# Routing cut into short stages, another split of its batches, a written-out end of the order, and later key chunks

**Profiler page.** How to read it: one execution, slowest core, us unless ns; L and a number is a source line. 1 busy time by engine, 2 the same in 40 slices (tenths; PEclk the granted TensorE clock), 3 DMA queues, 4 the chain that set the end, 5 groups by cost and what they waited for, 6 DMA issues and landing times.

```text
span 798.8 us, 20635 instructions
## 1 busy us (share of the span) xinstructions
PE 662.6 (83%) x8166; PEld 502.5 (63%) x8166; DVE 585.7 (73%) x1639; ACT 408.7 (51%) x1172; POOL 207.4 (26%) x212
## 2 busy tenths in 40 slices
PE   5767999999999698998652967889898999989973
PEld 3345777777777476777531965666666666666641
DVE  1346888888888889896746475788888887888743
ACT  3656666666666355664210222465555555565532
POOL 5211233333333311423425042222222222222100
PEclk9969999999999889999955896999999999999975
DMA  9666534445444424450022110000000001100000
GB/s 356 241 198 212 180 124 156 158 164 176 158 159 156 155 57 160 145 213 12 25 86 68 36 39 14 10 12 11 12 12 12 16 12 16 14 12 12 5 5 7
DMA packets 48255, 72.18 MB, mean 90 GB/s; under 512 B 2832, under 2 KB 43280, under 8 KB 45472
## 3 DMA queue, kind: packets, MB, share of 16 engines
q1 hardware_dynamic: 45120, 61.80, 23.0%
q0 software_dynamic: 2320, 5.18, 3.0%
q10 hardware_dynamic: 720, 3.88, 1.2%
HBM read 32.38 MB, written 38.47 MB: 89 GB/s over the span
## 4 chain that ended last, share of the span: by engine, by line
PE 48%; DVE 30%; issue 12%; ACT 6%; DMA 2%; POOL 0%; SPq 0%; DVEq 0%; POOLq 0%; ACTq 0%
PE bank L490 40%; PE bank L542 4%; DVE sc L1172 3%; PE bank L625 3%; DVE nmxa L1176 2%; DVE k L1506 2%; DVE scol L1548 1%; ACT kbd L1094 1%; ACT kbd L1095 1%; DVE q L1226 1%; DVE nmb L1231 1%; DVE k L1484 1%; DVE q L1575 1%; DMA xT_ld<-xT 1%; DVE y_d L1522 1%
## 5 line engine op out<-in xcount | busy, mean ns | idle before, releaser
L431 POOL TENSOR_TENSOR early<-early,recb 128x616 f32<-128x616 f32 x32 | 38.9, 1216 | 212.1 <-DVE recb L1262 212.1
L951 ACT ACTIVATE sc<-sc,nmxa 128x128 f32<-128x128 f32 x256 | 78.1, 389 | 9.6 <-DVE nmxa L1176 9.6
L1506 DVE TENSOR_TENSOR k<-bank,k_sb 128x512 f32<-128x512 f32 x64 | 41.1, 684 | 30.7 <-PE bank L490 20.1
L1172 DVE TENSOR_TENSOR sc<-bank,rel 128x512 f32<-128x512 f32 x64 | 41.1, 683 | 19.1 <-PE bank L490 19.1
L490 PE MATMUL bank<-k,xdT 128*128 128x512 f32 x96 | 49.1, 651 | 0.0
L1184 DVE COPY pTa<-bank 128x512 f32<-128x512 f32 x32 | 21.9, 691 | 33.7 <-PE bank L542 33.6
L490 PE MATMUL bank<-pTb,v 77*32 77x128 f32 x1024 | 37.3, 284 | 10.8 <-DVE pTb L1269 4.9
L408 POOL TENSOR_TENSOR rext<-rext,ones 128x1008 f32<-128x1008 f32 x16 | 29.9, 1868 | 60.3 <-ACT rext L936 60.3
L467 POOL TENSOR_TENSOR oTb<-x_all,row_sb 128x128 f32<-128x128 f32 x16 | 7.6, 478 | 142.9 <-DVE pTa L1527 135.5
L936 ACT ACTIVATE rext<-bank 128x512 f32<-128x512 f32 x64 | 34.8, 608 | 18.1 <-PE bank L490 18.1
L490 PE MATMUL bank<-kbd 32*128 32x256 f32 x256 | 38.1, 417 | 5.3 <-DVE kbd L1500 4.6
(11 more groups left out here) (269 smaller groups left out, 1812.6 us busy)
## 6 DMA issues: line engine op xcount, KB each, us to landing
rel_dram<-rext SPq DMA_DIRECT2D x16, 2040.0 KB, 7.1
rel<-rel_dram SPq DMA_DIRECT2D x16, 960.0 KB, 5.6
rext<-w_up SPq DMA_DIRECT2D x1, 1792.0 KB, 8.3
rel<-w_down SPq DMA_DIRECT2D x1, 1792.0 KB, 8.8
wb<-w_b ACTq DMA_DIRECT2D x1, 1604.0 KB, 16.7
xT_ld<-xT SPq DMA_DIRECT2D x16, 64.0 KB, 7.0
x_all<-x ACTq DMA_DIRECT2D x1, 1024.0 KB, 11.8
rel<-rel_dram SPq DMA_DIRECT2D x16, 64.0 KB, 5.7
```

Of the source, the lines that this page charges most:

```text
L431: G.tensor_tensor(pB[:, part, :], pB[:, part, :], recb[:, part].unsqueeze(2).broadcast_to([P, 8, C]), ALU.mult).then_inc(b_even, 1)
L951: last = A.activation(sc[:, h, :], sc[:, h, :], ACT.Exp, bias=nmxa[:, h:h + 1])
L1172: added = mark(V.tensor_tensor(sc[:, part[i], :], bank[2 * j + i][:].rearrange("p (a j) -> p a j", a=4), rel[:, t % 2, part[i], :], ALU.add))
L1506: V.tensor_tensor(scd[:, 4 * i:4 * i + 4, :], bank[(1, 2, 0, 1)[i]][:].rearrange("p (a t) -> p a t", a=4), const("causal").unsqueeze(1).br ...
```

**Timings so far.**

| what | before |
|---|---|
| time, median of 3 | 801.29 us (800.78 to 802.55) |
| the profiled execution | 800.58 us, its span 798.8 us |
| TensorE matmuls busy | 662.6 us (83%) |
| VectorE busy | 585.7 us (73%) |
| ScalarE busy | 408.7 us (51%) |
| GpSimd busy | 207.4 us (26%) |
| chain that ended last | PE 48%, DVE 30%, issue 12%, ACT 6%, DMA 2% |

**Reference program.**

```python
x = _layernorm(x + _L0_attn_ref(x, ...))         # "a": 16 heads of 8, relative positions
x = _layernorm(x + _L0_xattn_ref(x, ctx, ...))   # "b": 16 heads of 64
x = _layernorm(x + _L0_ffn_ref(x, ...))          # "m": 7 experts and a no-op, "r_": its routing
# second layer: "d", "e" and "f"

def _L0_ffn_ref(x, router_w, router_b, experts_inter, experts_out):
    weights = softmax(x @ router_w.T + router_b)           # 2048 tokens x 8
    topk_vals, topk_idx = top_k(weights, 2)
    # per expert: its first 256 tokens in token order
    sorted_indices = argsort(-expert_mask, axis=0)[:cap]
    inputs = x_flat[used_idx] * sorted_mask
    out = relu(inputs @ experts_inter) @ experts_out * in_w
    combined = zeros.at[used_idx].add(out) + x_flat * noop_weight
```

**Patch.** The four groups of batches become 8, 5, 2 and 1. On VectorE the long parts `r_b` and `r_c` are cut into eight (`r_s`, `r_p0`, `r_p1`, `r_b`, `r_n`, `r_rows`, `r_c`, `r_w`), which with `r_a` makes nine parts that have places of their own in the list. The running count over the batches of a group, a chain of one addition for each batch, is replaced by more accumulating matmuls in `rank` and one reduction and one addition in `r_n`. The order of the parts on VectorE is another one (`b_add`, `b_st` and `b_rec0` move among others); that of TensorE is the same cycle with `r_rank` and `keys` moved in. From round 14 on, each engine follows a written-out list (`TAIL1`) instead of the rounds. Six of the 24 key chunks are made in the first two rounds (`last_keys`) instead of ahead of them.

```diff
-BATCHES = ((0, 8), (8, 14), (14, 15), (15, 16))
+BATCHES = ((0, 8), (8, 13), (13, 15), (15, 16))
...
-    "pe": ("rel:1 r_rank:-6 b_x:-2 a_t0:-1 a_t1:-1 b_t0:-3 a_t2:-1 a_t3:-1 b_t1:-3 b_t2:-3 b_t3:-3 a_s b_q:-2 "
-            "b_s0:-2 b_s1:-2 a_v:-1 a_qkv:2 b_v0:-3 b_v1:-3 a_out:-1 b_out:-3 rel_last:2 b_r:-4 v0:-2 b_lg:-4").split(),
-    "dve": ("b_ag:-4 r_a:-5 v0:-3 r_b:-5 r_c:-6 a_t1:-1 a_t3:-1 b_t1:-3 b_t3:-3 a_m0 b_qhi:-2 a_m1 b_m0:-2 "
-            "b_m1:-2 b_l0:-2 b_m2:-2 b_l1:-2 b_l2:-2 a_div:-1 b_norm:-4 b_u0:-3 b_m3:-2 b_u1:-3 a_qkv:2 b_l3:-2 "
-            "b_sum0:-2 a_add:-1 b_add:-3 rel_last:2 a_st:-1 b_rec0:-2 a_ag:-1 b_st:-3 b_sum1:-2 a_ln:-1 "
-            "b_rec1:-2 b_lg:-4").split(),
...
+    "pe": ("a_t2:1 a_t3:1 b_t1:-1 b_t2:-1 b_t3:-1 a_s:2 keys:2 b_q a_v:1 b_s0 b_s1 a_qkv:4 b_v0:-1 b_v1:-1 "
+            "a_out:1 b_out:-1 rel_last:4 b_r:-2 v0 b_lg:-2 rel:4 b_x:1 a_t0:2 a_t1:2 r_rank:-3 b_t0").split(),
+    "dve": ("a_t3 b_t1:-2 b_t3:-2 a_m0:1 b_qhi:-1 a_m1:1 b_m0:-1 b_m1:-1 b_l0:-1 b_m2:-1 b_l1:-1 b_l2:-1 a_div "
+            "b_norm:-3 b_u0:-2 b_m3:-1 b_u1:-2 a_qkv:3 b_l3:-1 b_sum0:-1 a_add b_rec0:-1 a_st rel_last:3 "
+            "b_add:-2 a_ag b_sum1:-1 a_ln r_p1:-4 r_n:-5 b_lg:-3 r_w:-19 r_a:-3 r_b:-4 b_st:-2 r_s:-3 r_p0:-3 "
+            "b_rec1:-1 b_ag:-2 v0:-1 a_t1:1 r_rows:-4 r_c:-4").split(),
+    "act": ("a_e0:4 b_qlo:2 a_e1:4 a_e2:4 a_v:3 a_qkv:6 b_e0:2 keys:4 b_e1:2 a_e3:4 b_e2:2 b_e3:2 b_r a_ln:3 "
+            "v0:2 r_a rel0:6 rel1:6 b_x:3 rel2:6 rel3:6 a_t0:4 b_ln:1 b_t0:2 a_t2:4 b_t2:2").split(),
+    "pool": "b_n0:1 b_n1:1 r_send:-9 rel_fill:5".split(),
+    "sp": "load_rel:5 store_rel:6".split(),
+}
+
+UNTIL1 = 14
+UNTIL1 = 14
+TAIL1 = {
+    "pe": ("a_t0:12 a_t2:12 rel:14 b_x:13 v0:13 b_s0:12 b_t1:10 a_out:13 b_t2:9 r_rank:13 b_s1:13 r_rank:8 "
...
+    "dve": ("r_rows:13 b_m3:10 r_w:9 b_t3:9 b_m2:12 b_l2:10 b_m0:12 a_st:11 b_add:11 b_u1:10 b_t3:10 b_u0:9 "
+            "r_c:8 b_l3:12 b_l0:12 r_p1:13 r_w:7 b_add:10 v0:10 r_a:8 b_ag:11 b_l2:12 b_qhi:11 r_c:9 r_s:13 "
+            "b_l2:11 b_l1:10 a_ln:11 a_t3:11 r_b:13 b_m2:10 a_add:13 r_rows:6 b_sum0:11 b_l1:11 r_p0:10 r_p1:7 "
...
-def rounds(order):
-    for i in range(-8, B + 24):
+def rounds(order, until=B + 24, tail=()):
+    left = {}
+    for i in range(-8, until):
         for entry in order:
             name, _, shift = entry.partition(":")
-            if 0 <= i + int(shift or 0) < B:
-                yield name, i + int(shift or 0)
+            t = i + int(shift or 0)
+            if 0 <= t < B:
+                left[name] = t + 1
+                yield name, t
+
+    for entry in tail:
+        name, _, t = entry.partition(":")
+        if int(t) >= left.get(name, 0):
+            yield name, int(t)
...
-        cum = sb("cum", [P, B + 1, E + 1])
+        cum = sb("cum", [P, len(BATCHES), E + 1])
+        r_u8 = sb("r_u8", [P, E + 1])
...
+            def last_keys(t):
+                if t < 2:
+                    keys(18 + 3 * t, 21 + 3 * t)
+
...
                 lo, hi = BATCH_AT[t]
                 n = (hi - lo) * (E + 1)
                 pe.wait_ge(r_pick, sum(1 for b in BATCHES if b[1] <= hi))
-                if t + 3 < B:
+                if t + 4 < B:
                     pe.wait_ge(maxed["b"], 4 * (t + 4))
                 else:
                     pe.wait_ge(b_pT_dve, 2 * B)
                 pe.wait_ge(lg_sb, min(t + 2, B))
                 need(pe, r_slots, 2 * sum(1 for b in BATCHES if b[1] <= lo) - 1)
                 ps = bank[5][:, 2 * P:2 * P + n]
-                mm(ps, const("tri"), picked[:, lo:hi, :].rearrange("p s e -> p (s e)"), stop=False)
-                mm(ps, ones[:], cum[:, lo:hi, :].rearrange("p s e -> p (s e)"), start=False).then_inc(r_rank, 1)
+                flat = picked[:, lo:hi, :].rearrange("p s e -> p (s e)")
+                mm(ps, const("tri"), flat, stop=False)
+                for d in range(1, hi - lo):
+                    mm(ps[:, d * (E + 1):n], ones[:], flat[:, 0:n - d * (E + 1)], start=False, stop=False)
+                before = sum(1 for b in BATCHES if b[1] <= lo)
+                need(pe, r_cum, before)
+                mm(ps, ones[:], cum[:, before, :].unsqueeze(1).broadcast_to([P, hi - lo, E + 1]), start=False
+                   ).then_inc(r_rank, 1)
 
             a_qkv_(0)
             rel_last(0)
@@ -710,16 +788,16 @@
...
-            keys(14, 3 * XC)
+            keys(14, 18)
...
                 step(V.tensor_reduce(r_n[:, 0:n], lg[:, lo:hi, :], AX.X, ALU.max, negate=True))
                 V.tensor_tensor(lg[:, lo:hi, :], lg[:, lo:hi, :], wide(r_n[:, 0:n], n), ALU.add).then_inc(r_shift, 1)
 
-            def r_pick_(t):
-
+            def r_soft(t):
                 if t not in BATCH_AT:
                     return
                 lo, hi, n, nth = batch(t)
                 part, rows_ = slice(lo, hi), slice(0, n)
-                rev = const("rev").unsqueeze(1).broadcast_to([P, n, E + 1])
                 dve.wait_ge(r_exp, nth)
                 step(V.tensor_reduce(r_n[:, rows_], lg[:, part, :], AX.X, ALU.add))
                 step(V.reciprocal(r_n[:, rows_], r_n[:, rows_]))
-                step(V.tensor_tensor(lg[:, part, :], lg[:, part, :], wide(r_n[:, rows_], n), ALU.mult))
-                left = lg[:, part, :]
-                for k in range(2):
+                keep("r_s", t, V.tensor_tensor(lg[:, part, :], lg[:, part, :], wide(r_n[:, rows_], n), ALU.mult))
+
+            def r_pick_(k):
+
+                def f(t):
+                    if t not in BATCH_AT:
+                        return
+                    lo, hi, n, nth = batch(t)
+                    part, rows_ = slice(lo, hi), slice(0, n)
+                    rev = const("rev").unsqueeze(1).broadcast_to([P, n, E + 1])
+                    past("r_p0" if k else "r_s", t)
+                    left = r_ok[:, rows_, :] if k else lg[:, part, :]
                     step(V.tensor_reduce(topw[:, k, part], left, AX.X, ALU.max))
                     step(V.tensor_tensor(r_t[:, rows_, :], left, wide(topw[:, k, part], n), ALU.is_equal))
                     step(V.tensor_tensor(r_t[:, rows_, :], r_t[:, rows_, :], rev, ALU.mult))
                     step(V.tensor_reduce(r_c1[:, rows_], r_t[:, rows_, :], AX.X, ALU.max))
-                    step(V.tensor_tensor(one_hot[:, k, part, :], rev, wide(r_c1[:, rows_], n), ALU.is_equal))
+                    last = V.tensor_tensor(one_hot[:, k, part, :], rev, wide(r_c1[:, rows_], n), ALU.is_equal)
                     if k == 0:
-                        step(V.scalar_tensor_tensor(out=r_ok[:, rows_, :], in0=one_hot[:, 0, part, :], scalar=-2.0,
-                                                    in1=left, op0=ALU.mult, op1=ALU.add))
-                        left = r_ok[:, rows_, :]
+                        step(last)
+                        last = V.scalar_tensor_tensor(out=r_ok[:, rows_, :], in0=one_hot[:, 0, part, :], scalar=-2.0,
+                                                      in1=left, op0=ALU.mult, op1=ALU.add)
+                    keep(f"r_p{k}", t, last)
+                return f
+
+            def r_both(t):
+                if t not in BATCH_AT:
+                    return
+                lo, hi, n, nth = batch(t)
+                part = slice(lo, hi)
+                past("r_p1", t)
                 step(V.tensor_scalar(hit[:, :, part], topw[:, :, part], 0.0, None, ALU.is_gt))
                 step(V.tensor_tensor(one_hot[:, :, part, :], one_hot[:, :, part, :], of_both(hit[:, :, part], n), ALU.mult))
-                step(V.tensor_tensor(picked[:, part, :], one_hot[:, 0, part, :], one_hot[:, 1, part, :], ALU.add))
-                for s in range(lo, hi):
-                    last = V.tensor_tensor(cum[:, s + 1, :], cum[:, s, :], picked[:, s, :], ALU.add)
-                    if s + 1 < hi:
-                        step(last)
-                last.then_inc(r_pick, 1)
+                V.tensor_tensor(picked[:, part, :], one_hot[:, 0, part, :], one_hot[:, 1, part, :], ALU.add
+                                ).then_inc(r_pick, 1)
+
+            def r_count(t):
+
+                if t not in BATCH_AT:
+                    return
+                lo, hi, n, nth = batch(t)
+                if nth == len(BATCHES):
+                    return
                 dve.wait_ge(r_pick, nth)
-
-            def r_slots_(t):
+                step(V.tensor_reduce(r_u8[:], picked[:, lo:hi, :].rearrange("p s e -> p e s"), AX.X, ALU.add))
+                V.tensor_tensor(cum[:, nth, :], cum[:, nth - 1, :], r_u8[:], ALU.add).then_inc(r_cum, 1)
+
+            def r_rows(t):
 
                 if t not in BATCH_AT:
                     return
@@ -1347,6 +1453,7 @@
                     return const(name).unsqueeze(1).broadcast_to([P, n, E + 1])
 
                 dve.wait_ge(r_rank, nth)
+                dve.wait_ge(r_pick, nth)
                 ranks = bank[5][:, 2 * P:2 * P + n * (E + 1)].rearrange("p (s e) -> p s e", e=E + 1)
```

(63 more changed lines are left out.)

**Forecast.** VectorE and TensorE together were taken to bound the steady rounds, and sends the first layer's end. Savings of 9 + 10.5 + 3.5 + 2 = 25 us gave 776 us, between 766 and 789.

**After the run.** The edit saved 2.4% of the run time.

| | before | after |
|---|---|---|
| median | 801.71 us (800.78 to 802.55, 4 runs) | 782.38 us (780.07 to 785.52, 4 runs) |
| ratio | | 0.9761, 95% interval 0.9739 to 0.9783 |
| profiled execution, its span | 800.58 us, 798.8 us | 785.52 us, 783.7 us |

A forecast was written before the change was run, and what follows sets the result against it.

The forecast's parts named there:

- The first group costs 21.4 us and 8 to 10 of them are saved: Full rounds with the first group's routing: three took 76.0 us against 54.6 without routing; cutting it up saves 8 to 10.
- may be met less often: VectorE's routing in the first group's rounds: operations stretched beside GpSimd, such as the 1.81 us one, might occur less often.
- The second group now pays in full rounds what it paid in the drain: Second group's routing: its cost moves from the drain into full rounds, which roughly cancels.
- The drain gives 3 to 4 us: Drain ahead of the last batch's end: better interleaving and TensorE less often at half clock give 3 to 4 us.
- Experts start 10 to 11 us earlier by fewer sends: End of the first layer: most sends gone, two or four left, experts start near 427 us, 10 to 11 us earlier.
- some 5 us earlier: End of the first layer: the last batch's slots come some 5 us earlier than its own chain allowed before.
- 2 of the 4.3 us of the moved key chunks are kept at the start: Kernel start: six of ten key chunks leave it, worth up to 4.3 us; 2 us kept, as later rounds take them.
- The strongest way to the other side: Rounds and tail: waits between short parts and the fixed tail order cost 20 to 30 us, giving 804; slower, chance 0.04.

**Why the forecast of the way was right, and its parts were not.**

**The main cause.** The kernel went from 801.71 to 782.38 us, mostly because the routing of the first eight batches costs less in the full rounds: the three rounds that hold it took 77.5 us before and 64.1 us after, where 60.3 us would be three full rounds without routing (20.1 us each). Over half of these 13.4 us is VectorE waiting for GpSimd. When only two of GpSimd's fills were shortened in the kernel before, the three rounds lost 7.7 us and the kernel ran in 796.34 us. The new places of the routing's parts gain by the same thing: with the parts joined again in the changed kernel, three operations of VectorE were stretched beside GpSimd by 3.9 us, the three rounds grew by 4.1 us, and the kernel took 787.01 us. The two numbers overlap and must not be added. The 5.7 us that the rounds with shortened fills still took over those of the changed kernel were not isolated. Candidates in them are the chain of eight additions (1.57 us on VectorE) that went away, a fifth operation that stayed stretched (0.96 us instead of 0.23), and TensorE's clock (0.93 against 1.00).

**The condition.** With the new groups of batches (8, 5, 2 and 1 instead of 8, 6, 1 and 1) this gain was kept only with the written-out end. The new groups alone made the kernel before 14.6 us slower (816.35 us), and the changed kernel without the written-out end, with two of TensorE's waits as before, took 800.17 us, 17.8 us more than with it, of which the traces show 12.5 up to the experts' start. In both, 16 to 18 sends run in a row, the value products of the last batch start 3.1 to 3.2 us behind the first of them, and TensorE stalls in these products with no engine to wait for. Holding ten of the sends and all behind them back until the last products were done took 7.7 us off again (792.43 us); the other 10 us to the changed kernel were not isolated. The written-out list starts the 64 value products at 386.07 us, 2.3 us ahead of ten sends in a row, and they and the 16 output products beside the first five sends end at 394.0 us without such stalls. The changed kernel with the old groups was not run, so it is open whether they would do without a written-out end.

Point by point, by what the prediction said:

- *The first group costs 21.4 us and 8 to 10 of them are saved.* Right in kind, wrong in both sizes. The 21.4 us came from a round of 18.2 us, but that is the length of a round late in the layer, when no next batch is prepared any more. A full round is 20.1 us, so the cost was 17.2 us, and 3.8 us of it are left. The saving is 13.4 us. The term was sized too small because the prediction called the operations that GpSimd stretches something that "may be met less often". In the kernel before five of them were stretched by 7.2 us together, and none is after.
- *The second group now pays in full rounds what it paid in the drain (the stretch behind the full rounds), which cancels.* Not so: its picks and its slots still fall behind batch 11, and most of the time from there to the last norm is as before (76.8 against 79.6 us).
- *The drain gives 3 to 4 us.* It gave 0.4 us up to the last batch's value copy (13.3 us ahead at batch 11, 13.7 at batch 15). TensorE is at half clock earlier, after 3.81 us without work up to 373.17 us: a window from 372 to 392 us shows 0.68, where the kernel before still had 1.00 from 366 to 392 us. The 64 value products of one batch take 3.64 us there and 2.23 us at full clock.
- *Experts start 10 to 11 us earlier by fewer sends.* The prediction counted 20 sends from 414.85 us; there were 16, the last at 433.93 us, and six are left instead of the two or four it expected. From the last batch's value copy to the experts 2.5 us were gained, only 0.2 of them behind the last norm. The last slots do not come "some 5 us earlier": on VectorE the last two routings run interleaved, so batches 13 and 14 get their slots at 408.7 us, 9.7 us after the last norm, and all six sends start only then (7.3 us until the last one ends). The loads behind the sends also took longer, 4.3 to 5.1 us from issue to landing against 2.2 to 3.5 us. With the last norm and the routing of batches 13 and 14 put first, the first of the six sends went 2.8 us earlier, counted from the last batch's value copy (407.84 us in its trace), which shows the order as a part of the miss. The median was 778.51 us, 3.9 us lower, but the runs of the two kernels overlap.
- *2 of the 4.3 us of the moved key chunks are kept at the start.* 2.2 us were there at batch 0, 0.4 at batch 2, and nothing at batch 8. The keys that moved into the rounds took a part, and one round took 23.1 us where it was 21.4, with the clock at 0.93 and the 16 output products at 3.27 us instead of 1.95. No run isolated this.
- *The strongest way to the other side* was that the fixed order makes engines wait. It was the other way round: the kernel took 17.8 us more without the fixed order, and the danger was in the new groups, whose sends come earlier. The sum of the forecast, 25 us, lay near the measured 19.3 us by luck: one term too small (9 us, measured 13.4) stood beside three too large (10.5, 3.5 and 2 us, measured 2.5, 0.4 and nothing by batch 8).

The two traces show 15.1 us. The experts start 16.2 us earlier, but the unchanged code behind their start took 360.4 us in one and 361.5 us in the other. The other 4.2 us of the medians' difference come from which runs were traced: the trace before is 1.1 us faster than its median, the trace after 3.1 us slower. Which part of the kernel varies that much can't be read from them.

**What to carry to other kernels.**

Before a long stretch is charged to its own work, look for single operations that take many times what the same form takes elsewhere, and look at what the neighbour engine does in that very time; five such operations were 7.2 us here. Take the length of a round for a base from a round that does all the work of a round. When work is made ready earlier, ask what will run beside it: an earlier burst of indirect DMAs cost the kernel before 14.6 us, and where the changed kernel's rounds ran to the end, a single wait that kept ten sends off the last products gave 7.7 us back.

**What the runs showed of the hardware that I had not expected.**

**A burst of indirect DMAs holds up other engines.** Beside back-to-back sends of GpSimd (one each 1.27 us) TensorE stopped, mostly after one to five matmuls, for 0.3 to 1.8 us, with no releaser in the profile. With only the groups changed, the last batch's 80 products took 25.4 us. In the changed kernel, where the value products start ahead of the ten sends, the two stages end within 7.9 us at half clock. The stalls did not begin at once: in the four traces that have them (the kernel before with its eight sends, the new groups alone, the rounds run to the end, and the same with sends held) 43 to 46 of the 64 value products ran first. VectorE was held up too: with only the groups changed, one copy began 12.9 us after its input was done. What is short is not shown; "issue" only says that the profile has no wait. The Trainium skill says in "Runtime: NRT & Kernel Launch", section "Instruction fetch mechanics", that each engine refills its instruction memory by a DMA queue of its own and that this is mostly hidden; in the window of the burst the profile has one packet of the instruction queue, which neither proves nor excludes that the refill was late.

**VectorE waits for GpSimd with some forms only.** Beside GpSimd's elementwise operations, those of VectorE were stretched that read two operands from SBUF (1.81, 1.82 and 1.89 us for what takes 0.17 to 0.23 us), each until GpSimd's operation ended. Reductions of one operand (0.22 us) between them and copies from PSUM were not. The Trainium skill, "GPSIMD Engine Reference", section "8. Key points", says that GpSimd shares its SBUF interfaces with VectorE and collides with instructions that have two SBUF inputs; these traces agree.
